# First remainders of gathered rows made on GpSimd, behind a later gather

## The chip, the cores and the metric

The kernel runs on the 8 cores of one Trainium2 chip, each with its own share of the users and all with the same program. The metric is the device time of the slowest core in microseconds. Engines are TensorE (PE; its weight loads are PEld), VectorE (DVE), ScalarE (ACT), GpSimd (POOL) and SyncE (SP).

## What is computed

The reference is a recommender with capsule routing over a user's history. There are 512 users (64 on each core), each with a sequence of 200 item numbers, and a table of one 128-element row per item.

- The rows of the items of a user are gathered from the table.
- In three steps they are routed to 4 capsules: a softmax over the capsules gives coefficients, the weighted sum of the rows goes through a 128x512 weight with a bias, and the result is squashed by its length. After the first two steps the capsules are projected back, and their products with the rows are added to the routing logits.
- An attention of the newest item over the 4 capsules makes one final vector per user.
- The scores are the products of that vector with every row of the table.

## The kernel before

**Tiles of rows.** Only items that change the result are gathered: each user has 64 slots, so a tile of 128 rows (`exact[:, n, 0, :]`, 128 x 128 f32) holds two users. A core has two groups of 32 users, and a group has 16 tiles, so there are 32 tiles, numbered n. A group's tiles form blocks of 4, 4, 4, 2 and 2 (`BLOCK_TILES`). A stage is written `name:group.block` or `name:group.step`: `first:1.4` is the stage `first` of the last block of group 1, tiles 30 and 31.

**GpSimd** issues one indirect DMA (gather) for each tile (L474), which fetches 128 rows of 512 bytes by `index`. Ahead of gather n it waits until tile n-2 has landed:

```python
for n in range(GROUPS * TILES):
    g, t = divmod(n, TILES)
    if n >= GATHERS_IN_FLIGHT:          # 2
        tile_landed(pool, n - GATHERS_IN_FLIGHT)
    nc.gpsimd.indirect_dma_start(...)
```

`rows_landed` has one semaphore more than `GATHERS_IN_FLIGHT`, used in turn.

**Three bf16 parts.** TensorE works on bf16. A row in f32 is split in three: the high half of the f32 word, the first remainder (row minus high half, `exact[:, n, 1, :]`) and the second remainder (first remainder minus its high half, `exact[:, n, 2, :]`). The stage `split_rest` (L693) makes the first remainder of a whole block on VectorE when all its tiles have landed, and `split_low` (L699) makes the second, also on VectorE.

**What follows from a block.** `first` (TensorE) adds up the rows of each user for step 0; for the last block of a group it reads the f32 rows and waits only for their landing, for the others it reads the three parts and waits for `split_low`. `turn` (TensorE) transposes the parts of a block, `turn_copy_even` (ScalarE) and `turn_copy_odd` (VectorE) copy them to `partsT`. A routing step of a group is then `capsules`, `high`, `mid`, `low`, `turn_back`, `back_copy`, `project` (TensorE, 48 matmuls over all 16 tiles), `add_parts`, `scale`, `peak`, `shift`, `exp`, `total`, `invert`, `coefs`, `coef_low`, `routes`, `sum`, and the same for the next step. At the end `score` multiplies with the table and `score_copy` and SP bring the result out.

**The order is written out by hand.** `ORDER_TEXT` lists all stages of both groups in one row. TensorE, VectorE and ScalarE each go through it and issue what is theirs in that order, each instruction behind the semaphores that it needs. So an instruction that waits holds up whatever stands behind it on its engine. Matmuls are all recorded at L899, transposes at L966 and L1009.

**The table.** SP loads 4 of 20 pieces of the transposed table (312.5 KB each) early, and the other 16 once tiles 30 and 31 have landed.

## Time and profile before

| | |
|---|---|
| median of 3 runs | 127.8 us (127.68 to 127.91) |
| the profiled execution | 128.53 us |
| its slowest core | core 4, span 127.0 us |
| spans of all cores | 120.7 to 127.0 us |
| TensorE / VectorE / ScalarE / GpSimd busy | 79.8 / 48.2 / 25.4 / 33.1 us |
| mean granted clock of TensorE, core 4 | 0.659 of full speed |
| the 32 gathers, core 4 | first starts at 13.16 us, last at 72.01 us |

The span is the time from the first to the last instruction of a core; the execution's own time is a little longer. Busy times say how much an engine works, not what the end waits for; for that the chain that ended last is followed, and on each engine the idle time ahead of an instruction with what ended it. Times in a timeline count from the span's start.

### The profile page before, as it was taken

The numbers are of one execution on the slowest core, as the hardware profiler recorded it, in microseconds if no ns is written. First come the engines' busy times: TensorE is split into PE (matmuls) and PEld (weight loads), VectorE is DVE, ScalarE is ACT, GpSimd is POOL, SyncE is SP. The second block draws the span as 40 slices with busy tenths as digits, with TensorE's granted clock in tenths as the row PEclk, the third lists the DMA queues.
The fourth block names the chain that finished last, engine by engine and source line by source line (L and its number), as shares of the span: only waits on it lengthen the run. The fifth ranks groups of instructions, "written<-read, shape, count | busy, mean of one in ns | idle before, by whom it ended". The sixth has DMA issues, their size and how long they took to land.

```text
span 127.0 us, 2634 instructions; the slowest of 8 cores (120.7 to 127.0 us)
## 1 busy us (share of the span) xinstructions
PE 79.8 (63%) x904; PEld 48.1 (38%) x904; DVE 48.2 (38%) x180; ACT 25.4 (20%) x78; POOL 33.1 (26%) x37
## 2 busy tenths in 40 slices
PE   0004993170911098864894968899979999589600
PEld 0004910150601094741733964493738253222100
DVE  1276040405131234476317234948453633301300
ACT  0153301021100024120012202403221235523100
POOL 0030605555546655643555400000000000000000
PEclk9999999655555555555555555555555599968975
DMA  3153841111101112102111109899970050513650
GB/s 100 15 164 123 275 164 36 26 41 41 45 22 41 41 41 41 43 25 44 39 45 25 26 24 239 192 290 288 314 295 14 0 217 5 219 68 145 257 111 9
DMA packets 6418, 13.17 MB, mean 104 GB/s; under 512 B 1264, under 2 KB 3056, under 8 KB 6400
## 3 DMA queue, kind: packets, MB, share of 16 engines
q1 hardware_dynamic: 5056, 9.65, 24.5%
q0 software_dynamic: 1056, 2.13, 6.9%
q10 hardware_dynamic: 288, 1.17, 2.7%
q8 instruction: 9, 0.15, 0.5%
q14 instruction: 9, 0.07, 0.3%
HBM read 9.75 MB, written 3.20 MB: 102 GB/s over the span
## 4 chain that ended last, share of the span: by engine, by line
DMA 35%; PE 27%; issue 16%; DVE 7%; POOL 4%; ACT 3%; SPq 0%; DVEq 0%; POOLq 0%; ACTq 0%
DMA exact<-in_table,index 32%; PE turned L899 10%; PE capsules_bank L899 8%; PE logits_ps L899 5%; POOL exact L474 4%; PE sums_bank L899 4%; DMA seq<-in_seq 3%; ACT outst L585 1%; DVE top L651 1%; DVE keys L653 1%; PE sums_bank L1009 1%; ACT squares L555 1%; PE turned L966 1%; ACT small L559 0%; SPq L439 0%
## 5 line engine op out<-in xcount | busy, mean ns | idle before, releaser
L474 POOL DMA_INDIRECT exact<-in_table,index x32 | 31.8, 994 | 32.7 <-DMA exact<-in_table,index 20.9
L693 DVE TENSOR_TENSOR exact<-exact 128x512 f32<-128x512 f32 (+1 forms) x10 | 5.9, 586 | 26.9 <-DMA exact<-in_table,index 26.7
L899 PE MATMUL turned<-tableT_sb,final 128*32 128x448 f32 (+1 forms) x112 | 15.4, 675 | 0.8 <-ACT final L579 0.5
L966 PE MATMUL turned<-ident,exact 128*128 128x128 bf16 x96 | 12.0, 308 | 5.1 <-DVE exact L699 5.0
L899 PE MATMUL sums_bank<-even_coef,exact 128*128 128x2 bf16 (+1 forms) x92 | 5.5, 183 | 14.4 <-DVE exact L699 7.8
L966 PEld LDWEIGHTS turned<-ident,exact 128*128 128x128 bf16 x96 | 9.8, 144 | 6.8 <-issue 6.6
L899 PEld LDWEIGHTS sums_bank<-even_coef,exact 128*128 128x128 bf16 (+1 forms) x92 | 5.3, 127 | 17.1 <-issue 17.0
L899 PE MATMUL logits_ps<-projT,partsT 128*128 128x24 bf16 x192 | 9.0, 218 | 0.6 <-issue 0.6
L899 PEld LDWEIGHTS logits_ps<-projT,partsT 128*128 128x128 bf16 x192 | 8.7, 122 | 1.9 <-issue 1.9
L535 ACT COPY partsT<-turned 128x384 f32<-128x384 f32 x8 | 3.8, 479 | 23.4 <-issue 13.6
L899 PEld LDWEIGHTS turned<-tableT_sb,final 128*32 128x32 f32 x112 | 3.9, 126 | 9.6 <-issue 9.5
L899 PE MATMUL capsules_bank<-consts,slot_item 128*64 128x32 f32 x4 | 0.4, 298 | 11.2 <-DVE slot_item L659 11.2
L585 ACT COPY outst<-turned 128x448 f32<-128x448 f32 (+1 forms) x11 | 5.8, 528 | 8.2 <-PE turned L899 8.1
L899 PEld LDWEIGHTS sums_bank<-coef_parts,exact 128*128 128x128 bf16 x192 | 5.5, 103 | 4.1 <-issue 4.0
L899 PE MATMUL sums_bank<-coef_parts,exact 128*128 128x16 f16 x192 | 5.7, 173 | 1.9 <-DVE coef_parts L790 1.9
L899 PE MATMUL capsules_bank<-w_gram,sums 128*32 128x256 f32 x48 | 6.0, 593 | 0.1
L699 DVE TENSOR_TENSOR exact<-exact 128x512 f32<-128x512 f32 (+1 forms) x10 | 5.8, 582 | 0.7 <-issue 0.2
L899 PE MATMUL capsules_bank<-masked_gram,masked_coef 1*32 1x256 f32 x48 | 5.8, 588 | 0.0
L707 DVE COPY partsT<-turned 128x384 f32<-128x384 f32 x8 | 4.4, 556 | 3.5 <-PE turned L966 3.5
L899 PE MATMUL logits_ps<-consts,small 128*128 128x128 f32 x8 | 3.0, 474 | 3.1 <-DVE products L722 3.1
L899 PEld LDWEIGHTS capsules_bank<-consts,slot_item 128*64 128x64 f32 x4 | 0.3, 207 | 11.2 <-issue 11.2
L811 DVE COPY outst<-turned 128x448 f32<-128x448 f32 x3 | 1.9, 625 | 6.7 <-PE turned L899 6.7
(116 smaller groups left out, 95.2 us busy)
## 6 DMA issues: line engine op xcount, KB each, us to landing
tableT_sb<-in_tableT SPq DMA_DIRECT2D x20, 312.5 KB
scores<-outst SPq DMA_DIRECT2D x12, 224.0 KB, 2.9
params<-in_params ACTq DMA_DIRECT2D x1, 834.5 KB, 5.6
exact<-in_table,index POOLq DMA_INDIRECT x32
scores<-outst SPq DMA_DIRECT2D x2, 218.5 KB, 4.3
consts<-in_consts ACTq DMA_DIRECT2D x1, 306.0 KB, 2.6
seq<-in_seq SPq DMA_DIRECT2D x2, 25.0 KB, 3.3
newest<-in_table,newest_index POOLq DMA_INDIRECT x1, 3.7
```

The lines of the kernel that those rows point to most:

```text
L474: nc.gpsimd.indirect_dma_start(out=exact[:, n, 0, :], out_offset=None, in_=table, in_offset=bass.IndirectOffsetOnAxis(ap=index[:, g, t:t + ...
L535: nc.scalar.copy(partsT[:, at:at + PAIR, :, :].rearrange("d t i s -> d (t i s)").bitcast(F32), turned[0][:, 0:PAIR * TURN_WORDS]).then_inc ...
L555: nc.scalar.activation(squares[g][:, :], caps_ps[g], ACT.Square, accum_out=s["square_sum"]).then_inc(squares_ready[g], 1)
L585: nc.scalar.copy(outst[g][:, at:at + size], score[scored % 2][:, 0:size]).then_inc(score_copied[scored % 2], 1)
L651: then(nc.vector.max(out=eight, in_=keys[:, :]))
L653: then(nc.vector.match_replace(out=keys[:, :], in_to_replace=eight, in_values=keys[:, :], imm_value=GONE))
L693: nc.vector.tensor_tensor(exact[:, here, 1, :], exact[:, here, 0, :], high_half(exact[:, here, 0, :]), ALU.subtract).then_inc(rest_ready, 1)
L699: nc.vector.tensor_tensor(exact[:, here, 2, :], exact[:, here, 1, :], high_half(exact[:, here, 1, :]), ALU.subtract).then_inc(low_ready, 1)
L707: nc.vector.tensor_copy(partsT[:, at:at + PAIR, :, :].rearrange("d t i s -> d (t i s)").bitcast(F32), turned[1][:, 0:PAIR * TURN_WORDS]).t ...
L811: nc.vector.tensor_copy(outst[g][:, at:at + size], score[scored % 2][:, 0:size]).then_inc(score_copied[scored % 2], 1)
L899: return nc.tensor.matmul(out_, lhsT, rhs, start=start, stop=stop, skip_group_check=True)
L966: last = nc.tensor.transpose(dst[:, j * P:(j + 1) * P], part(g * TILES + pair * PAIR + j // X_PARTS, j % X_PARTS), ident16[:, :])
```

## The change

`split_rest` disappears from `ORDER_TEXT` and from VectorE. GpSimd makes the first remainder itself, tile by tile instead of block by block: it issues gather n, then waits for the landing of tile n-3, makes its remainder, and goes on to gather n+1. The three last remainders follow behind the last gather. `GATHERS_IN_FLIGHT` is 3, so there are four `rows_landed` semaphores, and the wait ahead of a gather is gone. `split_low` waits for as many first remainders as there are tiles up to the end of its block; `rest_ready` counts tiles now.

```diff
-GATHERS_IN_FLIGHT = 2
+GATHERS_IN_FLIGHT = 3
...
-split_rest:0.0 masked:0.1 split_low:0.0 first:0.0 turn:0.0
+masked:0.1 split_low:0.0 first:0.0 turn:0.0
...
-turn_copy_odd:1.1 first:1.1 split_rest:1.2 mid:0.1 high:0.1 capsules:0.1 share_bias:1.0 low:0.1 split_low:1.2 one_plus:0.1 spread_bias:0.1 square:0.1 denominator:0.1 split_rest:1.3 first:1.0 turn_back:0.1
+turn_copy_odd:1.1 first:1.1 mid:0.1 high:0.1 capsules:0.1 share_bias:1.0 low:0.1 split_low:1.2 one_plus:0.1 spread_bias:0.1 square:0.1 denominator:0.1 first:1.0 turn_back:0.1
 log:0.1 first:1.2 length:0.1 split_low:1.3 turn:1.2 back_copy:0.1 inverse:0.1 project:0.1
-split_rest:1.4 turn_copy_even:1.2 sum:1.0 factor:0.1 first:1.3 add_parts:0.1
+turn_copy_even:1.2 sum:1.0 factor:0.1 first:1.3 add_parts:0.1
 split_low:1.4 first:1.4 turn:1.3 high:1.0 capsules:1.0 turn_copy_odd:1.2 spread_factor:0.1 scale:0.1 accumulate:0.1
...
             pool.wait_ge(index_ready, 1)
+            def split_rest(n):
+
+                tile_landed(pool, n)
+                nc.gpsimd.tensor_tensor(exact[:, n, 1, :], exact[:, n, 0, :], high_half(exact[:, n, 0, :]), ALU.subtract
+                                        ).then_inc(rest_ready, 1)
+
             for n in range(GROUPS * TILES):
                 g, t = divmod(n, TILES)
-                if n >= GATHERS_IN_FLIGHT:
-                    tile_landed(pool, n - GATHERS_IN_FLIGHT)
                 nc.gpsimd.indirect_dma_start(
                     out=exact[:, n, 0, :], out_offset=None, in_=table,
                     in_offset=bass.IndirectOffsetOnAxis(ap=index[:, g, t:t + 1], axis=0)
                 ).then_inc(rows_landed[n % len(rows_landed)], 16)
+                if n >= GATHERS_IN_FLIGHT:
+                    split_rest(n - GATHERS_IN_FLIGHT)
+            for n in range(GROUPS * TILES - GATHERS_IN_FLIGHT, GROUPS * TILES):
+                split_rest(n)
...
-                if stage == "split_rest":
+                if stage == "split_low":
+
                     b, here = g * BLOCKS + i, tiles_of(g, i)
-                    block_landed(dve, g, i)
-                    nc.vector.tensor_tensor(exact[:, here, 1, :], exact[:, here, 0, :], high_half(exact[:, here, 0, :]), ALU.subtract
-                                            ).then_inc(rest_ready, 1)
-                elif stage == "split_low":
-
-                    b, here = g * BLOCKS + i, tiles_of(g, i)
-                    dve.wait_ge(rest_ready, b + 1)
+                    dve.wait_ge(rest_ready, here.stop)
                     nc.vector.tensor_tensor(exact[:, here, 2, :], exact[:, here, 1, :], high_half(exact[:, here, 1, :]), ALU.subtract
                                             ).then_inc(low_ready, 1)
```

The ten `split_rest` entries leave the order in the same way; nothing else in it changes.

## Rows read from the trace of the kernel before

**Rows 1.** The page: slices of 3.18 us, busy tenths, TensorE's granted clock, transfers.

```profile
POOL 0030605555546655643555400000000000000000
PEclk9999999655555555555555555555555599968975
DMA  3153841111101112102111109899970050513650
```

**Rows 2.** The page: the chain that ended last, by line.

```profile
DMA exact<-in_table,index 32%; PE turned L899 10%; PE capsules_bank L899 8%; PE logits_ps L899 5%; POOL exact L474 4%; PE sums_bank L899 4%; DMA seq<-in_seq 3%; ACT outst L585 1%; DVE top L651 1%; DVE keys L653 1%; PE sums_bank L1009 1%; ACT squares L555 1%; PE turned L966 1%; ACT small L559 0%; SPq L439 0%
```

**Rows 3.** Groups of instructions: count, busy us, mean ns, idle before and its releasers.

```profile
L474 POOL DMA_INDIRECT exact<-in_table,index x32 | 31.8, 994 | 32.7 <-DMA exact<-in_table,index 20.9 <-issue 7.3 <-DVE index L666 4.5
...
L693 DVE TENSOR_TENSOR exact<-exact 128x512 f32<-128x512 f32 (+1 forms) x10 | 5.9, 586 | 26.9 <-DMA exact<-in_table,index 26.7
```

**Rows 4.** GpSimd's timeline: start us, duration us, instruction, idle before.

```profile
22.45 0.95 POOL L474 DMA_INDIRECT exact<-in_table,index  x1 [1.16 <-DMA exact<-in_table,index]
...
60.01 0.95 POOL L474 DMA_INDIRECT exact<-in_table,index  x1 [1.81 <-DMA exact<-in_table,index]
61.26 0.95 POOL L474 DMA_INDIRECT exact<-in_table,index  x1 [0.30 <-issue]
...
72.01 1.11 POOL L474 DMA_INDIRECT exact<-in_table,index  x1 [1.73 <-DMA exact<-in_table,index]
```

**Rows 5.** Core 4's chain in order of time: start us, us, what.

```profile
13.16 5.18 DMA exact<-in_table,index
...
21.73 0.72 issue
...
63.40 3.62 DMA exact<-in_table,index
...
72.01 2.84 DMA exact<-in_table,index
```

**Rows 6.** Groups again, and GpSimd's timeline: short instructions of both engines.

```profile
L786 DVE TENSOR_TENSOR coef<-exp_weights,total 128x128 f32<-128x128 f32 x4 | 1.1, 286 | 0.0
...
L624 DVE MEMSET tiny<- 128x1 f32 x1 | 0.1, 59 | 1.1 <-PEq L1151 1.1
...
0.52 0.10 POOL L1151 MEMSET const-float32-1.0<- 128x1 f32 x1
0.55 0.11 POOL L1151 MEMSET const-bfloat16-1.0<- 128x1 bf16 x1
```

**Rows 7.** Timeline of VectorE and GpSimd: remainders beside gathers.

```profile
30.60 0.94 POOL L474 DMA_INDIRECT exact<-in_table,index  x1 [0.30 <-issue]
30.65 0.69 DVE L699 TENSOR_TENSOR exact<-exact 128x512 f32<-128x512 f32 x1
...
37.62 0.69 DVE L699 TENSOR_TENSOR exact<-exact 128x512 f32<-128x512 f32 x1
37.71 1.42 POOL L474 DMA_INDIRECT exact<-in_table,index  x1 [0.30 <-issue]
...
68.77 0.69 DVE L699 TENSOR_TENSOR exact<-exact 128x512 f32<-128x512 f32 x1 [0.15 <-issue]
...
69.03 1.25 POOL L474 DMA_INDIRECT exact<-in_table,index  x1 [0.30 <-issue]
```

**Rows 8.** TensorE's timeline: from first:1.2 to first:1.4.

```profile
69.76 0.51 PE L899 MATMUL sums_bank<-even_coef,exact 128*128 128x2 bf16 x12
...
74.98 0.98 PE L899 MATMUL sums_bank<-even_coef,exact 128*128 128x2 f32 x4 [1.20 <-DMA exact<-in_table,index]
```

**Rows 9.** Spans of the cores, and core 3's chain.

```profile
core 3: 126.8 us, clock 0.684
core 4: 127.0 us, clock 0.659
...
13.41 6.26 DMA exact<-in_table,index
...
75.55 0.98 PE sums_bank L899 x4
```

More of the change, by code:

```diff
@@ L103 @@
 ORDER_TEXT = """
-split_rest:0.0 masked:0.1 split_low:0.0 first:0.0 turn:0.0
-newest_copy:0.0 newest:0.0 split_rest:0.1 split_low:0.1 turn_copy_even:0.0 turn_copy_odd:0.0 turn:0.1
-masked:0.0 turn_copy_even:0.1 turn_copy_odd:0.1 split_rest:0.2 first:0.1 split_low:0.2 share_masked:0.-1 share_bias:0.0 split_rest:0.3 turn_copy_even:0.2 split_low:0.3
-first:0.2 first:0.4 split_rest:0.4 turn:0.2 sum:0.0 turn_copy_odd:0.2 first:0.3 turn:0.3 capsules:0.0
+masked:0.1 split_low:0.0 first:0.0 turn:0.0
+newest_copy:0.0 newest:0.0 split_low:0.1 turn_copy_even:0.0 turn_copy_odd:0.0 turn:0.1
+masked:0.0 turn_copy_even:0.1 turn_copy_odd:0.1 first:0.1 split_low:0.2 share_masked:0.-1 share_bias:0.0 turn_copy_even:0.2 split_low:0.3
+first:0.2 first:0.4 turn:0.2 sum:0.0 turn_copy_odd:0.2 first:0.3 turn:0.3 capsules:0.0
 turn_copy_odd:0.3 turn_copy_even:0.3 split_low:0.4 mid:0.0 high:0.0 low:0.0 one_plus:0.0 turn:0.4
 turn_copy_odd:0.4 denominator:0.0 inverse:0.0 spread_bias:0.0 square:0.0 log:0.0 length:0.0
-turn_back:0.0 split_rest:1.0 back_copy:0.0 project:0.0 factor:0.0 spread_factor:0.0 add_parts:0.0 split_low:1.0 scale:0.0 turn_copy_even:0.4 peak:0.0 shift:0.0 exp:0.0 turn:1.0 total:0.0 share_masked:0.0 turn_copy_odd:1.0 invert:0.0 split_rest:1.1 turn_copy_even:1.0 coefs:0.0 coef_low:0.0
+turn_back:0.0 back_copy:0.0 project:0.0 factor:0.0 spread_factor:0.0 add_parts:0.0 split_low:1.0 scale:0.0 turn_copy_even:0.4 peak:0.0 shift:0.0 exp:0.0 turn:1.0 total:0.0 share_masked:0.0 turn_copy_odd:1.0 invert:0.0 turn_copy_even:1.0 coefs:0.0 coef_low:0.0
 turn_copy_even:1.1 split_low:1.1 share_masked:1.-1 routes:0.0 turn:1.1 share_bias:0.1 sum:0.1
-turn_copy_odd:1.1 first:1.1 split_rest:1.2 mid:0.1 high:0.1 capsules:0.1 share_bias:1.0 low:0.1 split_low:1.2 one_plus:0.1 spread_bias:0.1 square:0.1 denominator:0.1 split_rest:1.3 first:1.0 turn_back:0.1
+turn_copy_odd:1.1 first:1.1 mid:0.1 high:0.1 capsules:0.1 share_bias:1.0 low:0.1 split_low:1.2 one_plus:0.1 spread_bias:0.1 square:0.1 denominator:0.1 first:1.0 turn_back:0.1
 log:0.1 first:1.2 length:0.1 split_low:1.3 turn:1.2 back_copy:0.1 inverse:0.1 project:0.1
-split_rest:1.4 turn_copy_even:1.2 sum:1.0 factor:0.1 first:1.3 add_parts:0.1
+turn_copy_even:1.2 sum:1.0 factor:0.1 first:1.3 add_parts:0.1
 split_low:1.4 first:1.4 turn:1.3 high:1.0 capsules:1.0 turn_copy_odd:1.2 spread_factor:0.1 scale:0.1 accumulate:0.1
```

## The prediction, made before the changed kernel ran

> **What bounds the kernel now.** I read the page first. In the strip of slices the reader is to see GpSimd busy at about half from slice 6 to slice 22 (counted from 0) and at nothing after, and the transfers at a tenth or two over the same stretch: neither is full [rows 1]. The chain of the page says the same: the transfers into `exact` are 32% of the span, no other line over 10% [rows 2]. Then the groups of instructions: the 32 gathers keep GpSimd busy for 31.8 us and leave it idle for 32.7, of which 20.9 waiting for an earlier gather to land; VectorE's ten first remainders (L693) take 5.9 us and stand behind 26.9 us of waiting for landings [rows 3]. GpSimd's timeline gives the pace: gather 4 starts at 22.45, gather 31 at 72.01, 27 steps in 49.56 us, 1.84 us each. Two gathers that needn't wait for a landing start 1.25 us apart (60.01 and 61.26: 0.95 busy, 0.30 idle) [rows 4]. The chain in order of time shows why the pace is slower than 1.25: from the landing of the gather two back to the next start 0.72 us pass, and a gather takes 2.84 us, or 3.62, to land [rows 5]. So the stage goes by landing, not by GpSimd's work. Behind it TensorE starts the last block of sums at 74.98 [rows 8], and up to the end of the span at 127.0 [rows 9] 52.0 us of routing and scores follow.
>
> **What is removed.** The wait for the gather two back. Gather n now has to wait only for tile n-4, through the remainder ahead of it. At 1.25 us or more a step, four steps are 5.0 us, over the 3.62 us of the slow gather, so in steady state GpSimd finds its tile landed and waits for nothing. Only the first landing (5.18 us after the start, beside table pieces [rows 5]) stops it.
>
> **What is added: x.** Between two gathers GpSimd makes a remainder of 128x128; the period is 1.25 + x. No row shows GpSimd doing this. Lower bound: VectorE's tensor_tensor of 128x128 f32, 0.28 us. Upper bound: that plus a start from standstill as after a landing, 0.28 + 0.72 = 1.00. In between lie two readings: halfway from 0.28 to 0.28 plus the 0.30 gap, 0.43; and VectorE's 0.28 times the ratio of the two engines' memsets of one column (0.105 to 0.059 us, 1.78), 0.50 [rows 6]. The memsets of GpSimd start 0.03 us apart, which says that the 0.30 gap belongs to the gather and not to every instruction. I take **x = 0.45**, a period of 1.70. The Trainium skill (GPSIMD Engine Reference, section on performance versus the Vector engine) speaks against the change: it puts two-input elementwise work at 1.96 times VectorE's time. By it, an estimate, x would be 0.55 and the time about 2.8 us above my sum. No row here shows it.
>
> **Collisions.** Gathers of 0.95 us become 1.42 and 1.25 where one starts just behind the start of a remainder on VectorE (37.71 behind 37.62, 69.03 behind 68.77), but a gather that was first (30.60, the remainder at 30.65) isn't lengthened [rows 7]. Over all 32 gathers the excess is 31.8 - 32 x 0.95 = 1.4 to 1.5 us [rows 3], 0.076 for each of VectorE's 20 remainders, first and second. VectorE keeps ten, but GpSimd now has two instructions a period to be caught. I charge 10 x 0.076 x 2 = 1.5 us. This agrees in direction with the Trainium skill (SBUF — State Buffer, section on who interferes with whom), where a VectorE instruction with two SBUF inputs and a GpSimd instruction that reads SBUF shut each other out for an instruction's length. By that rule the remainder on GpSimd is exposed as well, and can in turn hold VectorE.
>
> **What is moved.** VectorE loses 5.9 us of work, which was hidden: it waited 26.9 us for landings ahead of it [rows 3]. In its queue those waits stood ahead of routing work of group 0 (`coefs:0.0` behind `split_rest:1.1`, `mid:0.1` behind `split_rest:1.2`). Group 0 gets that time back, but I count none of it, because the gathers stay the bound. What the change takes back is the lag. Tile n's remainder stands behind gather n+3, so `split_low` of a block waits for GpSimd to have issued three more gathers. For the block of tiles 24 to 27 that means: gather 30, then remainder 27, then `split_low` on VectorE, then on TensorE in its fixed order `first:1.2`, `turn:1.2`, `project:0.1`, `first:1.3`, and only then `first:1.4`. Queued behind that `split_low` on VectorE are `one_plus:0.1` and `denominator:0.1`; ScalarE and TensorE wait for them only later, under TensorE's 4.03 us. In before, that row of TensorE work ran from 69.76 to 73.78 (4.03 us) and then waited 1.20 us for the last landing [rows 8]. So now the last landing isn't what `first:1.4` waits for: from the start of gather 30 it is 0.95 (gather) + 0.45 (x) + 0.14 (signal, as from the landing at 74.85 to TensorE at 74.98) + 0.69 (`split_low`, L699) + 0.14 + 4.03 = 6.40 us. The last landing would be there at 1.70 + 2.84 = 4.54 after gather 30. SP's sixteen late table pieces wait for that last landing and fill the transfers in slices 24 to 29 [rows 1]; that landing moves forward by more than `first:1.4` does, so the scores find the pieces there as before. The four semaphores instead of three, and the shorter order, cost nothing.
>
> **The sum.** It is made on the core that comes out last, and that is core 3: its first gather starts at 13.41 and lands 6.26 us later, at 19.67; its `first:1.4` starts at 75.55; its span is 126.8 [rows 9]. The 4.03 us are core 4's.
> - Gather 4: 19.67 + 0.72 (start after a landing) + 0.45 = 20.84.
> - Gather 30: 20.84 + 26 x 1.70 = 65.04, with collisions 66.54.
> - `first:1.4`: 66.54 + 6.40 = 72.94, 2.6 us before 75.55. Span 126.8 - 2.6 = 124.2.
> - Core 4 in the same way: landing 18.34, gather 30 at 65.21, `first:1.4` at 71.61, 3.4 earlier; span 127.0 - 3.4 = 123.6.
>
> The tail of 51 to 52 us is left as it is. The slowest span falls from 127.0 to 124.2, by 2.8; the profiled execution took 128.53, so 125.7. Its time lies 0.7 above the median of 127.8 of the runs: **125.0 us** against that median. The slope is 28 us per us of x (26 periods, gather 4 and remainder 27), so x = 0.55 brings no gain.
>
> **Rivals.**
> - *GpSimd's remainder is as cheap as VectorE's* (x = 0.28): 28 x 0.17 = 4.8 less, 120.2. For: the memsets 0.03 apart. Against: each of them takes longer than VectorE's. 0.12.
> - *The remainder is merely dearer*, x 0.55 to 0.75: at 0.65, 28 x 0.20 = 5.6 more, 130.6. GpSimd's own work is then the bound. For: the ratio of 0.50 is of an instruction that reads nothing. 0.13.
> - *Slower, by a standstill*: the gather behind a remainder can't be prepared while the remainder runs and pays 0.72 where it paid 0.30. x = 0.87, 28 x 0.42 = 11.8 more, 136.8. It decides from a standstill of 0.10 us on. Against: gathers whose wait was met pay only 0.30. 0.10.
> - *Collisions at full price*: all ten `split_low` hit at 0.45, 3.0 beyond my 1.5: 128.0. For: GpSimd will be busy nearly all the time, so almost each is met by something. 0.12.
> - *The transfers set the pace themselves*: with more in flight each takes longer to land, and a step stays 1.84. Then gather 30 on core 3 is 20.84 + 26 x 1.84 = 68.68, `first:1.4` 75.08, 0.5 earlier, and core 4's gains 1.3: slowest span 126.5 instead of 127.0, 127.3. For: no stretch has over two in flight. Against: a pair lands as quickly as one. 0.08.
>
> **How the numbers follow.** The forecast itself (x 0.35 to 0.55, collisions about as charged) has 0.45; its own range is 122 to 127.5. The two rivals at the ends, 120.2 and 136.8, and the upper half of the dearer remainder lie outside or at the edge of what is kept: range 120.3 to 130.5. TensorE's granted clock, at 1.2 GHz from slice 8 to 31 and back near 2.4 GHz behind [rows 1], can come back sooner or later and is inside it. The bounds of x alone, 0.28 and 1.00, would give 120.2 and 140.4. Faster by over 0.2%, which is about what a measurement of this kernel can tell: 0.43 of the forecast's 0.45, 0.12 of the cheap case, 0.04 of collisions, 0.04 of the transfers' pace, 0.63. Within 0.2%: 0.07. Slower: 0.30.
>
> **What would show it.** Starts of neighbouring gathers 1.70 us apart with a remainder between them; GpSimd busy over 70% from slice 6 to 20 with next to no wait for a landing after the first; `first:1.4` behind `first:1.3` without idle time, near 72.9 on core 3. A gap of over 0.5 us ahead of gathers is the standstill, VectorE's remainders over 0.69 us the collisions, idle time until landings the transfers' pace. Wrong it would be above all by x.

## The result, and the profile after

The changed kernel took 126.30 us in its profiled execution, where the kernel before took 128.53. Over the undisturbed runs on one chip, two of the changed kernel's four, the ratio to before is **0.9891 [0.9862, 0.992]**: 1.1% faster, 1.4 us, half of the 2.8 us of the forecast. The medians over all runs hardly differ, 128.06 after and 127.85 before, since the other two took 129.61 and 131.10. Further down the same kernel runs on two more chips: 0.9668 [0.9593, 0.9743] and 0.9764 [0.9641, 0.9888]. So by these ratios the sign was right on all three chips, and the size lies between 1.4 and 4.3 us. Ratios use only runs in which no half of the cores (0 to 3 or 4 to 7) was more than 1% longer than the other at a lower clock; where a kernel below had next to none, the spans of both halves over all its runs are given.

The page after, slowest core (3): slices of 3.1 us, as in [rows 1].

```profile
POOL 0030747888988888888891000000000000000000
PEclk9999999655555555555557985555555579985995
DMA  2283970101111111211114989893000031521560
```

```profile
PE 35%; issue 16%; POOL 15%; DVE 12%; DMA 8%; another core or an unknown queue 4%; ACT 3%; DVEq 1%; SPq 0%; ACTq 0%; POOLq 0%
```

GpSimd is busy at seven to nine tenths where it was at half, and is done with its last remainder near 67 us where its last gather ended at 73; all transfers are 8% of the chain, where those into `exact` alone were 32% [rows 2]. The groups that answer to [rows 3], from the same core:

```profile
L478 POOL DMA_INDIRECT exact<-in_table,index x32 | 32.4, 1013 | 9.9 <-issue 5.0 <-DVE index L674 4.5 <-DMA exact<-in_table,index 0.3
L473 POOL TENSOR_TENSOR exact<-exact 128x128 f32<-128x128 f32 x32 | 13.2, 415 | 3.1 <-DMA exact<-in_table,index 2.6
```

The 20.9 us of waiting for landings are down to 2.9: 1.8 for the first tile, 0.8 for the last, and 0.3 that are the ordinary gap of 0.16 ahead of two gathers. GpSimd's timeline on core 4, as in [rows 4]: gather 4, remainder 1, and the end of the stage.

```profile
18.87 0.95 POOL L478 DMA_INDIRECT exact<-in_table,index  x1 [0.26 <-issue]
19.84 0.41 POOL L473 TENSOR_TENSOR exact<-exact 128x128 f32<-128x128 f32 x1
...
60.38 0.95 POOL L478 DMA_INDIRECT exact<-in_table,index  x1 [0.16 <-issue]
61.35 0.41 POOL L473 TENSOR_TENSOR exact<-exact 128x128 f32<-128x128 f32 x1
61.92 0.95 POOL L478 DMA_INDIRECT exact<-in_table,index  x1 [0.16 <-issue]
62.88 0.41 POOL L473 TENSOR_TENSOR exact<-exact 128x128 f32<-128x128 f32 x1
63.45 1.46 POOL L478 DMA_INDIRECT exact<-in_table,index  x1 [0.16 <-issue]
```

A step is 0.95 + 0.02 + 0.41 + 0.16 = 1.54 us. The remainder takes 0.41, but the gap ahead of the gather shrinks from 0.30 to 0.16, so x is 0.29 and not 0.45. Gather 30 is 43.05 us behind gather 4: 26 steps of 1.54 are 40.0, and the rest, 3.0 us, is gathers lengthened to 1.2 or 1.46. On core 3 gather 30 starts at 61.94. Every gather of core 4 that lasts 1.46 us starts 0.05 to 0.06 us behind the start of a `split_low` of four tiles (L702), and both that last 1.2 start as closely behind one of two tiles:

```profile
56.74 0.69 DVE L702 TENSOR_TENSOR exact<-exact 128x512 f32<-128x512 f32 x1 [2.13 <-POOL exact L473]
56.80 1.46 POOL L478 DMA_INDIRECT exact<-in_table,index  x1 [0.16 <-issue]
```

Now the place where the gain went. First core 3, then core 4: `project:0.0` on TensorE, and `add_parts:0.0` on VectorE, which waits for it.

```profile
48.25 2.25 PE L902 MATMUL logits_ps<-projT,partsT 128*128 128x24 bf16 x48 [0.56 <-ACT projT L573]
...
54.04 0.69 DVE L757 TENSOR_REDUCE step_logits<-logits_ps 128x128 f32<-128x512 f32 x1 [5.35 <-remote]
...
54.07 0.95 POOL L478 DMA_INDIRECT exact<-in_table,index  x1 [0.16 <-issue]
```

```profile
49.45 0.69 DVE L757 TENSOR_REDUCE step_logits<-logits_ps 128x128 f32<-128x512 f32 x1 [2.02 <-PE logits_ps L902]
```

On core 3 TensorE's 48 matmuls end at 50.50 by their records, and VectorE starts 3.5 us later; "remote" is where the trace finds no releaser. Cores 0 and 1 show the same (idle 4.3 and 6.8 us ahead of L757), cores 2 and 4 to 7 don't. I call this a late answer of TensorE. It isn't the only one on core 3: VectorE's `sum:0.1` (L715) starts at 65.03, 3.7 us behind the matmuls that it reads, and a copy of ScalarE (L543) at 65.10, 1.8 us behind its own. Of the waits (us in total, times, longest):

```profile
DVE sums L715 <- remote: 5.2, 1, 5.2
```

The last block of sums, as in [rows 8], and TensorE behind the `split_low:1.1` at 56.74: core 4 and then core 3. The row of ten matmuls is `first:1.3` (6) with `first:1.4` (4) right behind.

```profile
57.69 0.58 PE L969 MATMUL turned<-ident,exact 128*128 128x128 bf16 x4 [1.50 <-DVE exact L702]
...
67.96 1.17 PE L902 MATMUL sums_bank<-even_coef,exact 128*128 128x2 bf16 x10
```

```profile
72.02 0.75 PE L902 MATMUL sums_bank<-even_coef,exact 128*128 128x2 bf16 x10
```

Behind `first:1.4` core 3 has a pause that it did not have in the kernel before, between the 39th and the 40th of the 48 matmuls of a `sum`, with no releaser:

```profile
84.06 0.41 PE L902 MATMUL sums_bank<-coef_parts,exact 128*128 128x16 f16 x9 [2.06 <-issue]
```

Cores 4, 6 and 7 pause at the same matmul for 1.48, 1.21 and 1.21 us; in the kernel before cores 2 and 5 did, for 0.94 and 2.04. The cores, as in [rows 9]:

```profile
core 1: 123.9 us, clock 0.654
...
core 3: 124.7 us, clock 0.686
core 4: 121.2 us, clock 0.664
core 5: 117.3 us, clock 0.709
```

Core 4 has gained 5.8 us of span, core 5 9.6, core 3 only 2.1. Each run's time is that of its slowest core, and in all four runs that was core 3 or core 1.

### The profile page after: what moved, and what is told of

Same layout as the page of the kernel before. It is cut to its first block, busy times and chain, and to the rows that moved or that the text cites. A ratio compares the mean times of both kernels' runs of the same rounds, so it can differ in the third digit from the quotient of the medians.

```text
span 124.7 us, 2626 instructions; the slowest of 8 cores (117.3 to 124.7 us)
## 1 busy us (share of the span) xinstructions
PE 79.4 (64%) x904; PEld 47.1 (38%) x904; DVE 43.0 (34%) x170; ACT 25.4 (20%) x78; POOL 46.8 (38%) x69
## 3 DMA queue, kind: packets, MB, share of 16 engines
q0 software_dynamic: 1056, 2.13, 6.7%
## 4 chain that ended last, share of the span: by engine, by line
PE 35%; issue 16%; POOL 15%; DVE 12%; DMA 8%; another core or an unknown queue 4%; ACT 3%; DVEq 1%; SPq 0%; ACTq 0%; POOLq 0%
POOL exact L478 11%; PE turned L902 10%; PE capsules_bank L902 10%; PE logits_ps L902 7%; PE sums_bank L902 6%; DMA exact<-in_table,index 5%; POOL exact L473 4%; DMA seq<-in_seq 3%; PE turned L969 2%; DVE top L659 1%; DVE keys L661 1%; ACT squares L563 1%; DVE proj_rest L721 1%; PE sums_bank L1012 1%
## 5 line engine op out<-in xcount | busy, mean ns | idle before, releaser
L478 POOL DMA_INDIRECT exact<-in_table,index x32 | 32.4, 1013 | 9.9 <-issue 5.0
L969 PE MATMUL turned<-ident,exact 128*128 128x128 bf16 x96 | 11.3, 291 | 8.6 <-issue 4.7
L473 POOL TENSOR_TENSOR exact<-exact 128x128 f32<-128x128 f32 x32 | 13.2, 415 | 3.1 <-DMA exact<-in_table,index 2.6
L969 PEld LDWEIGHTS turned<-ident,exact 128*128 128x128 bf16 x96 | 9.0, 135 | 10.6 <-issue 10.3
L702 DVE TENSOR_TENSOR exact<-exact 128x512 f32<-128x512 f32 (+1 forms) x10 | 5.8, 585 | 19.9 <-POOL exact L473 19.9
L902 PE MATMUL sums_bank<-even_coef,exact 128*128 128x2 bf16 (+1 forms) x92 | 4.9, 178 | 10.5 <-DVE exact L702 8.3
L902 PEld LDWEIGHTS sums_bank<-even_coef,exact 128*128 128x128 bf16 (+1 forms) x92 | 4.6, 118 | 13.2 <-issue 13.1
L543 ACT COPY partsT<-turned 128x384 f32<-128x384 f32 x8 | 3.8, 478 | 22.0 <-PE turned L969 14.0
L757 DVE TENSOR_REDUCE step_logits<-logits_ps 128x128 f32<-128x512 f32 x4 | 2.8, 691 | 10.1 <-remote 5.3
L715 DVE TENSOR_REDUCE sums<-sums_bank 128x128 f32<-128x256 f32 x4 | 1.7, 426 | 9.7 <-remote 5.2
L577 ACT ACTIVATE expd<-shifted 128x128 f32<-128x128 f32 x4 | 1.2, 305 | 17.7 <-DVE shifted L774 17.7
```

The source lines that it names most:

```text
L473: nc.gpsimd.tensor_tensor(exact[:, n, 1, :], exact[:, n, 0, :], high_half(exact[:, n, 0, :]), ALU.subtract).then_inc(rest_ready, 1)
L478: nc.gpsimd.indirect_dma_start(out=exact[:, n, 0, :], out_offset=None, in_=table, in_offset=bass.IndirectOffsetOnAxis(ap=index[:, g, t:t + ...
L543: nc.scalar.copy(partsT[:, at:at + PAIR, :, :].rearrange("d t i s -> d (t i s)").bitcast(F32), turned[0][:, 0:PAIR * TURN_WORDS]).then_inc ...
L702: nc.vector.tensor_tensor(exact[:, here, 2, :], exact[:, here, 1, :], high_half(exact[:, here, 1, :]), ALU.subtract).then_inc(low_ready, 1)
L715: nc.vector.reduce_sum(sums[g][:, :].rearrange("d (k m) -> d m k", k=K), sums_ps[g].rearrange("d (i m k) -> d m k i", i=C_PARTS, k=K), axis=AX
L757: nc.vector.reduce_sum(step_logits[g][:, :].rearrange("p (t c) -> p t c", t=TILES), logits_ps[g][:, :].rearrange("p (t a c) -> p t c a", t ...
```

## The experiments

Chips are lettered, A being that of the result above; kernels of one letter ran on the same chip. "Halves" are the spans of cores 0 to 3 and of cores 4 to 7: of each half the median core, of that the median over all runs. The kernel before has 126.8 / 124.8 us on B, 126.3 / 124.0 on C, 126.8 / 123.9 on D, 126.2 / 125.7 on E and 124.3 / 126.1 on F.

**The pace alone (chip B).** The kernel before with

```
-GATHERS_IN_FLIGHT = 2
+GATHERS_IN_FLIGHT = 3
```

> The kernel before with one edit: a gather waits for the landing of the third gather before it instead of the second. VectorE keeps the remainders. Theory A (the time before went into waiting for landings; what GpSimd does beside is dear): the gathers come down from 1.84 us apart to 1.25 to 1.40, so gather 31 starts near 55 to 58 us on core 4 and first:1.4 lies behind group 0's chain on TensorE, near 65 to 67; time 0.96 to 0.98 of before, better than the changed kernel's 0.989. Theory B (moving the remainders off VectorE is what gave the time): 0.99 to 1.00 of before. Theory C (more gathers in flight disturb TensorE's stages on some cores, as on cores 0, 1 and 3 of the changed kernel): the pace falls as in A, but one or two cores still stall 3 us or more at project:0.0 and the time is 0.98 to 1.00.

Measured: 142.0 us median of 8 runs against 129.6; halves **137.5 / 114.2**. The pace alone gives cores 4 to 7 ten us, more than the whole change does, and takes ten from the others. Core 1's page and timeline, and two lines of the cores:

```profile
PE   0008976000000000099787898989998899958920
...
POOL 0022587777877771000000000000000000000000
```

```profile
23.05 1.14 PE L899 MATMUL capsules_bank<-newest,consts 64*128 64x128 f32 x4
...
46.81 0.56 DVE L707 COPY partsT<-turned 128x384 f32<-128x384 f32 x1 [20.21 <-remote]
...
52.07 0.94 POOL L474 DMA_INDIRECT exact<-in_table,index  x1 [0.35 <-issue]
...
58.44 0.37 ACT L539 COPY newest_rows<-capsules_bank 128x256 f32<-128x256 f32 x1 [37.85 <-issue]
```

```profile
core 1: 139.6 us, clock 0.656
...
core 6: 111.8 us, clock 0.709
```

GpSimd issues its gathers 1.21 us apart without a break up to 53.0. TensorE's transposes and its four matmuls for `newest` end at 24.2; VectorE gets to the turned block at 46.81, ScalarE to the newest rows at 58.44, 34 us late, and TensorE stands empty from 24.2 to 59.3. The trace books ScalarE's wait as "issue" and VectorE's as "remote": it finds no releaser for either. No wait for a landing falls into VectorE's 20 us here, but on core 0 of the same execution VectorE's wait for one is met at 27.57, while ScalarE waits until 31.07 for matmuls that ended at 26.83. What TensorE itself waits for isn't held up in that way: core 0's `first` starts at 40.35, 0.14 behind the end of the `split_low` that it waits for. TensorE itself, though, stands still on core 0 between single matmuls of `first`, from 40.6 to 60.7 us, ten times for 1.0 to 2.6 us and with no releaser:

```profile
PE sums_bank L899 <- issue: 18.6, 10, 2.6
```

So it isn't only its answers that come late. Theory C comes nearest, but the waits are in the first stage and not at `project:0.0`, on all of cores 0 to 3, and the time is 1.10 of before, which no theory had.

**The remainder two gathers behind (chip B).** In the changed kernel,

```
-GATHERS_IN_FLIGHT = 3
+GATHERS_IN_FLIGHT = 2
```

> The changed kernel with the remainder two gathers behind its tile instead of three. On an undisturbed core first:1.4 hangs on group 0's chain, which stands in the queues behind split_low:1.1, and that waits for the remainder of tile 23 behind gather 26. Theory A: the pace stays 1.54 us, the remainder of tile 23 comes one gather (1.5 to 1.7 us) earlier, first:1.4 comes 1.2 to 1.6 us earlier on cores 2, 4 to 7, and the time is about 0.980 of before. Theory B (GpSimd then waits for landings again, which take 2.6 us or more): the gathers go 0.1 to 0.3 us farther apart and the time is 0.99 to 1.01. Theory C (the slowest core is set by a stall of TensorE at project:0.0 that has nothing to do with the lag): most cores gain 1 us or more, the time stays 0.987 to 0.991.

Measured: 129.3 us median of 6 (before 129.6), halves 126.0 / 120.2. The changed kernel itself did not run on this chip, so the comparison with it is across chips. VectorE's wait at `split_low:1.1` on core 4 falls from 2.13 to 0.59 us, as theory A has it, but GpSimd now waits 5.0 us in front of its remainders for landings where it waited 1.2, and gather 31 on that core starts at 67.00 instead of 63.45. By its time this is theory B, but 2.6 of the 3.55 us are there at gather 4 (21.46 instead of 18.87): the lag of two waits for the first tile, 3.0 us, and the gathers behind it go as close as before. With VectorE and ScalarE still waiting up to 8.7 us for TensorE on cores 0, 1 and 3, nothing is won.

**Each remainder made twice (chip B).** In the changed kernel, ahead of the remainder that counts:

```
+                if n < 24:
+                    nc.gpsimd.tensor_tensor(spare[:, n, :], exact[:, n, 0, :], high_half(exact[:, n, 0, :]), ALU.subtract)
```

> The changed kernel, but the remainders of the first 24 tiles are made twice on GpSimd, the first time into a spare tile. This measures what a remainder costs the gathers: 0.41 us longer steps for 24 gathers. Theory A (GpSimd's pace sets when the last block can start): gathers about 1.95 us apart, gather 31 some 9 to 10 us later, time 1.05 to 1.07 of before. Theory B (a stall of TensorE on one core sets the end and covers part of GpSimd's work): 1.02 to 1.05.

Measured: 1.031 [1.0234, 1.0385], halves 128.7 / 129.2. Gathers are 1.88 us apart where no collision lengthens them (39.88 and 41.76 on core 4), so the second remainder costs 0.34; cores 4 to 7 are 7.7 to 9.3 us longer than with one (121.5 on chip F, 119.9 on C), about what 24 such steps give (8.2). Every us of GpSimd shows on those cores. On cores 0 to 3 it shows for less, and they are no longer the slower half: `add_parts:0.0` has no late answer on any core, and the one "remote" wait left is 7.5 us of ScalarE on core 1, for an early copy.

**Group 0 ahead of block 1.1 (chip B).** In the order of the changed kernel `split_low:1.1`, `turn:1.1`, its copies and `first:1.1` move behind `share_bias:0.1 sum:0.1 high:0.1 capsules:0.1 mid:0.1 low:0.1`:

```
-turn_copy_even:1.1 split_low:1.1 share_masked:1.-1 routes:0.0 turn:1.1 share_bias:0.1 sum:0.1
-turn_copy_odd:1.1 first:1.1 mid:0.1 high:0.1 capsules:0.1 share_bias:1.0 low:0.1 split_low:1.2 ...
+share_masked:1.-1 routes:0.0 share_bias:0.1 sum:0.1
+high:0.1 capsules:0.1 mid:0.1 low:0.1 split_low:1.1 turn:1.1 turn_copy_even:1.1 turn_copy_odd:1.1 first:1.1 share_bias:1.0 split_low:1.2 ...
```

> The changed kernel with one change of order: split_low:1.1, turn:1.1, its copies and first:1.1 stand behind group 0's share_bias:0.1, sum:0.1, capsules:0.1, high:0.1, mid:0.1 and low:0.1 instead of ahead of them, so group 0's chain no longer waits for the remainder of tile 23. Theory A: group 0's chain is 1.5 to 2 us earlier, first:1.4 then hangs on the landing of gather 31 (near 66 us) and comes 1 to 1.5 us earlier; time 0.978 to 0.985. Theory B (the work moved behind then delays turn_back:0.1 and project:0.1 as much): 0.988 to 0.995. Theory C (the slowest core's stall decides): undisturbed cores gain, the time stays within 0.003 of 0.989.

Measured: 0.9965 [0.9899, 1.0031], halves 124.8 / 120.9. `first:1.3` with `first:1.4` starts at 68.18 on core 4 (67.96 in the changed kernel) and 67.75 on core 6 (68.63): what group 0 gains ahead it gives back behind. By these starts it is theory B; the ratio's interval allows no choice, and cores 0, 1 and 3 have their late answers here too (3.4, 6.2 and 4.9 us idle ahead of L757).

**The changed kernel again (chip C).**

> The changed kernel itself, beside the three below on one chip. The theory that the four runs before left: while gathers start close behind each other, what cores 0 to 3 wait for from TensorE arrives late (in the kernel with the pace alone changed, gathers 1.21 us apart, up to 35 us; in the changed kernel, 1.54 us apart, 4 to 8 us on cores 0, 1 and 3; with the remainders made twice, 1.95 us apart, hardly at all), and cores 4 to 7 show nothing of it. By this theory: cores 4 to 7 at 117 to 122 us in every run, one of cores 0, 1, 3 at 124 to 128 us, and the time 0.985 to 1.00 of before. Rival (an accident of those runs): cores 0 to 3 and 4 to 7 alike, time near 0.97.

Measured: **0.9668** [0.9593, 0.9743], halves 122.2 / 119.9. In its profiled execution cores 1 and 3 have late answers at `add_parts:0.0` (4.2 and 5.0 us idle) and again behind it, cores 0, 2 and 4 to 7 none. The split of the halves is there, smaller than I expected, and the time is the rival's. One of the six runs took 141.5 us, with cores 2 and 3 at 133.9 and 139.9.

**The same spacing without the change (chip C).** The kernel before, three gathers in flight, and

```
+                    past = exact[:, n - GATHERS_IN_FLIGHT, 0, :]
+                    if n < 27:
+                        nc.gpsimd.tensor_tensor(spare[:, n - GATHERS_IN_FLIGHT, :], past, high_half(past), ALU.subtract)
```

> The kernel before with a gather waiting for the landing of the third before it, VectorE keeping the remainders, and GpSimd making 24 remainders a second time into a spare tile whose values nobody reads, so that its gathers start as far apart as in the changed kernel (1.54 us). Theory A (the spacing of the gathers decides, whoever makes the remainder that counts): the late answers of TensorE on cores 0 to 3 shrink from tens of us to 4 to 8 us, the slowest core from 139 to 124 to 130 us; time 0.97 to 1.01. Theory B (VectorE's remainders or the third gather in flight cause them): they stay at 20 us or more and the time at 1.05 to 1.10.

Measured: 128.6 us median of 8 (before 129.7), halves **125.0 / 117.8**. Spaced to 1.54 us, the longer half falls from 137.5 to 125.0 and the shorter one rises from 114.2 to 117.8 (on another chip). That is theory A. And cores 4 to 7 are 2.1 us shorter than in the changed kernel: on an undisturbed core the gain is the pace's. Whether the 2.1 us are the price of moving the remainder stays open, since here the last five gathers also go 1.21 to 1.25 us apart and not 1.54, which is 1.5 us by itself. Why cores 0 to 3 lose more here than in the changed kernel at the same step (the last five gathers have nothing between them) stayed open.

**A pause (chip C).** In the changed kernel, behind each gather and its remainder, and in a second version with the remainder two gathers behind as well:

```
+                nc.gpsimd.memset(spare[:, n:n + 1], 0.0)
```

> The changed kernel with a memset of one column on GpSimd behind each gather and its remainder (about 0.1 us and its gap), so gathers about 1.70 us apart instead of 1.54. Theory A (late answers of TensorE fall with the spacing): cores 0 to 3 lose their waits of 4 us and more and come level with cores 4 to 7; all cores near 122 to 125 us, since group 0's chain is 26 gathers long (26 times 0.1 to 0.16 us later); time 0.970 to 0.985. Theory B (their length doesn't depend on the spacing): every core later by 3 to 4 us; time 1.00 to 1.02.

> As the run before, with the remainder two gathers behind its tile instead of three, so tile 23's remainder comes one gather (1.7 us) earlier. Theory A: as the run before less 1.0 to 1.7 us, 0.960 to 0.975 of before. Theory B (GpSimd waits for landings at a lag of two): equal to the run before, or slower.

Measured: 127.8 us median of 6 with halves 121.7 / 120.5; and 0.9677 [0.9588, 0.9765], halves 122.9 / 121.1. GpSimd's timeline on core 4 shows that the edit was hardly one:

```profile
41.49 0.41 POOL L474 TENSOR_TENSOR exact<-exact 128x128 f32<-128x128 f32 x1
41.83 0.11 POOL L485 MEMSET spare<- 128x1 f32 x1
42.09 1.16 POOL L479 DMA_INDIRECT exact<-in_table,index  x1 [0.15 <-issue]
```

The memset starts 0.07 us before the remainder's record ends and puts the gather off by 0.03. Neither theory of the pause was tested. The second version is then little else than the changed kernel with a lag of two, and on the same chip its cores 4 to 7 take 121.1 against 119.9: that lag gains nothing. In the profiled execution of the first version a wait of core 1 for TensorE lasted 24.3 us, and its span was 142.9.

**Gathers that nobody waits for (chip D).** The kernel before, and behind its last gather

```
+            for n in range(24):
+                nc.gpsimd.indirect_dma_start(
+                    out=spare[0:P, n, :], out_offset=None, in_=table,
+                    in_offset=bass.IndirectOffsetOnAxis(ap=index[0:P, 1, n % TILES:n % TILES + 1], axis=0)
+                ).then_inc(spare_landed, 16)
+            pool.wait_ge(spare_landed, 16 * 24)
```

> The kernel before, unchanged up to its last gather; behind that, GpSimd issues 24 gathers more, one right behind the other (1.21 us apart, 29 us in all, about 73 to 102 us), into a spare tile that nobody reads. No engine waits for them. Theory A (gathers issued close behind each other by themselves delay what cores 0 to 3 wait for from TensorE): cores 4 to 7 stay within 2 us of before, cores 0 to 3 stand 5 to 30 us longer, with the long waits of VectorE and ScalarE for TensorE now in this stretch; time 1.04 to 1.25. Theory B (the late answers came from the third gather in flight in the first stage, or from its order of work): all cores within 2 us of before; time 1.00 to 1.015. Theory C (the cores 0 to 3 are slow in any kernel that is shorter): as B.

Measured: **159.6 us** against 130.1, halves 155.8 / 135.8. Core 0, TensorE's and ScalarE's and GpSimd's timeline:

```profile
75.13 0.99 PE L907 MATMUL sums_bank<-even_coef,exact 128*128 128x2 f32 x4 [1.40 <-DMA exact<-in_table,index]
...
90.44 0.19 ACT L551 COPY sums<-sums_bank 128x32 f32<-128x32 f32 x1 [18.98 <-remote]
...
90.77 1.08 PE L907 MATMUL capsules_bank<-w_gram,sums 128*32 128x256 f32 x8 [13.98 <-issue]
...
101.93 0.94 POOL L481 DMA_INDIRECT spare<-in_table,index  x1 [0.30 <-issue]
...
107.41 0.27 ACT L555 CAST proj_parts<-capsules_bank 128x128 bf16<-128x128 f32 x1 [16.79 <-remote]
```

TensorE ends `first:1.4` at 76.12, ScalarE copies the sums at 90.44: 14.3 us. TensorE ends `capsules:1.0` at 91.85, ScalarE takes them at 107.41: 15.6 us, and 4.5 us behind the end of the last gather. From there on none is late. In the kernel before the same two hand-offs take 0.1 us each. TensorE takes ScalarE's sums at once (90.77, 0.14 behind their end). Full transfers alone aren't the reason: the 16 table pieces fill them to nine tenths in the kernel before too [rows 1], with no late answer, and in the first stage of the pace alone they stand at one or two tenths.

Cores 4 to 7 have no late answer at all. They are longer for another reason: TensorE waits at `score` for a piece of the table (`turned<-tableT_sb,final` <- DMA `tableT_sb<-in_tableT`), 5.4, 12.7, 5.1 and 13.4 us on cores 4 to 7, where no core of the kernel before waits for one.

**The same with 64 rows each (chip D).** `0:P` becomes `0:64`.

> As the run before, with 64 rows in each of the 24 gathers more instead of 128. If the number of rows asked for per us is what delays TensorE's answers, and GpSimd needs as long for half the rows, cores 0 to 3 lose less than half of what they lose in the run before; if a gather's time falls with its rows (to about 0.6 us), the same loss over half the time; if the number of gather instructions counts, the same loss.

Measured: 159.6 us, halves 156.2 / 127.6. A gather of 64 rows keeps GpSimd busy for 0.91 us, one of 128 for 0.95, and cores 0 to 3 lose as much: on them it isn't the number of rows. On cores 4 to 7 half the rows cost 8 us less, and the waits for the table are down to 1.3 to 3.3 us: there it is the rows, or their bytes, in the way of the table.

**Arithmetic in their place (chip D).**

```
+            for again in range(3):
+                ...
+                for n in range(24):
+                    nc.gpsimd.tensor_tensor(spare[:, n, :], exact[:, n, 0, :], high_half(exact[:, n, 0, :]), ALU.subtract
+                                            ).then_inc(spare_made, 1)
```

> The kernel before, and behind the landing of its last gather GpSimd makes 72 remainders of 128 x 128 (three times 24) into a spare tile, one right behind the other: 72 times about 0.42 us, so 30 us of a GpSimd that computes and issues no transfer. Theory A (it is the issue of gathers that delays TensorE's answers): no core over 1.5 us longer than before, time 1.00 to 1.01. Theory B (any GpSimd that is busy without a break does it): cores 0 to 3 5 us or more longer, 1.04 and up.

Measured: 1.0083 [0.9983, 1.0183], halves 127.7 / 125.8. GpSimd busy without a break (72 remainders, mean 0.413 us) leaves TensorE's answers alone; what it costs, 1 to 2 us, isn't distinguishable from none. It is the gathers, and not a busy GpSimd.

**Gathers with the wait of before (chip D).** The 24 with `wait_ge` on the landing of the second before.

> As the run with 24 gathers more, but each waits for the landing of the second before it, as in the kernel before, so they go 1.3 to 1.9 us apart. Theory A (the spacing counts): cores 0 to 3 within 2 us of before, time 1.00 to 1.015. Theory B (any 24 gathers more do it): 5 us or more on cores 0 to 3, as in the run with no wait.

Measured: 146.2 us, halves 141.1 / 138.9, outside both theories, and no measure of either: they went 1.2 to 6.9 us apart, waiting for landings, so the last started at 131 to 136 us and set the spans itself. The last copies of scores ended at 118.6 to 127.3 us (in the kernel before, on chip A, at 115.0 to 120.8). Cores 1 and 2 had "remote" waits for TensorE, of 6.5 us and less than 3, the others none.

**Twelve of them (chip E)**, back to back and with the wait.

> The kernel before with 12 gathers more behind the last, one right behind the other (15 us, 73 to 88 us), awaited by nobody. With 24 of them cores 0 to 3 were 29 us longer, which is as long as those gathers lasted, and cores 4 to 7 12 us. Theory A (TensorE's answers are held as long as the stream lasts): 12 gathers cost cores 0 to 3 10 to 16 us and cores 4 to 7 0 to 6 us. Theory B (a loss that builds up with the number of gathers): under 8 us on cores 0 to 3.

> The same 12 gathers more, each waiting for the landing of the second before it, so about 2.8 us apart in this stretch (24 of them took to 137 us and set the span themselves; 12 end near 107). Theory A (the spacing decides): the last scores leave 0 to 3 us later than before on all cores, time 1.00 to 1.025. Theory B (the number decides): as the run with the 12 back to back.

Measured: back to back 144.2 us, halves 130.1 / **140.7**; with the wait 1.0298 [1.0115, 1.0481], halves 127.2 / 129.3. With the wait no core has a late answer. So the number of gathers doesn't decide. The spacing does, or how many are under way at a time, which goes with it: no run here separates the two. And on this chip it is cores 4 to 7 that lose. Core 5, back to back:

```profile
75.69 0.98 PE L907 MATMUL sums_bank<-even_coef,exact 128*128 128x2 f32 x4 [1.12 <-DMA exact<-in_table,index]
...
92.02 0.19 ACT L551 COPY sums<-sums_bank 128x32 f32<-128x32 f32 x1 [19.71 <-remote]
```

15.3 us from TensorE's last matmul to ScalarE, about the 14 us that the twelve gathers lasted. Against my expectation cores 2 and 3 also ran long in the profiled execution (140.0 and 139.0). They have no late answer, but wait for the table, core 2 for 10.8 us and core 3 for 9.2:

```profile
PE turned L907 <- DMA tableT_sb<-in_tableT: 10.8, 1, 10.8
```

The waiting gathers cost 2.6 us by the medians and 3.8 by the ratio, a little more than expected.

**A real pause (chips E and F).** The memset now has 96 columns; the second version has the remainder two gathers behind.

> The changed kernel with a memset of 96 columns behind each remainder on GpSimd (the memset of one column cost only 0.03 us a gather, since it overlapped the remainder); from that, about 0.1 to 0.2 us a gather, so gathers 1.65 to 1.75 us apart. Theory A (TensorE's answers come late by the spacing of the gathers; none is late at 1.95 us, 4 to 8 us are lost at 1.54 us): cores 4 to 7 later by 3 to 5 us than in the changed kernel (119.9 to 120.8 us), so at 123 to 125; cores 0 to 3 level with them; time 0.975 to 0.99 of before. Theory B (what is late comes by chance, whatever the spacing): cores 0 to 3 stay 2 us or more above cores 4 to 7.

> As the run before with the remainder two gathers behind its tile. Theory A: 1.5 us earlier than the run before on all cores: cores 4 to 7 at 121.5 to 123.5, the time 0.965 to 0.98 of before, the version with the least spread. Theory B: as the run before.

Measured on E: 0.9838 [0.9718, 0.9958], halves 123.1 / 124.2; and 0.9868 [0.9706, 1.0029], 123.7 / 123.7. No core of either profiled execution has a "remote" wait. Steps are 1.66 us (gathers at 40.55 and 42.21 on core 4), 0.12 more than without.

> The changed kernel beside its spaced version on one chip, since the spaced one so far ran only on a chip where the extra gathers held up cores 4 to 7 and not cores 0 to 3. Theory A (spacing): one half of the cores gains 4 us or more over before, the other half is 2 us or more behind it, with waits of 4 us and more of VectorE or ScalarE for TensorE. Theory B (chance): both halves alike, and like the spaced version.

> The spaced version (1.66 to 1.68 us between gathers) on the same chip as the changed kernel. Theory A: both halves within 1.5 us of each other near 123 to 124.5 us, no long waits for TensorE, and a smaller spread over the runs; its time within 1 us of the changed kernel's median, the changed kernel being the faster on the undisturbed half. Theory B: the same split between the halves as in the changed kernel.

Measured on F: the changed kernel **0.9764** [0.9641, 0.9888], halves 119.0 / 121.5, the spaced one 0.9776 [0.9653, 0.9898], halves 121.1 / 123.2. The waits of cores 5 and 7 in the changed kernel (us in total, times, longest):

```profile
DVE step_logits L757 <- remote: 6.5, 1, 6.5
...
DVE sums L715 <- remote: 3.4, 1, 3.4
```

```profile
DVE step_logits L757 <- remote: 5.0, 1, 5.0
ACT proj_parts L555 <- remote: 2.7, 1, 2.7
```

The other six cores have none, and in the spaced kernel no core has. Yet the halves stay 2.1 us apart in it (2.4 in the changed kernel, 1.8 in the one before), against my theory A: the long waits go with the spacing, the difference of the halves does not, and the spaced kernel's six runs hold one of 137.99 too. In time the pause costs what it gives back. No version here beats the changed kernel by what can be measured.

## Why the prediction was right in sign and wrong in size

- **What bounds the kernel** was read rightly: the wait for landings (20.9 us) set the pace, and went. The pace alone, without the move, gives the undisturbed half 10 us.
- **x.** Taken as 0.45, measured 0.29, at the lower bound of 0.28. The remainder itself takes 0.41; what I missed is that the gap ahead of a gather isn't the gather's own: it falls from 0.30 to 0.16 behind another instruction. The rival with x = 0.28 had the right pace and 0.12. The Trainium skill (GPSIMD Engine Reference, section on performance versus the Vector engine) gives 1.96 times VectorE's duration for a two-input instruction; the trace has 0.41 to 0.28, 1.45 times, and by the x of 0.55 that I had estimated from the page there would have been no gain. The measurement decides.
- **Collisions.** Charged 1.5 us; measured 26 steps less 26 times 1.54: 2.1 us on core 3 and 3.0 on core 4. The charge was 0.7 to 0.5 of it, and its working was wrong: I spread the price evenly over all instructions and doubled it for the remainder. What lengthens a gather is the `split_low` that starts just ahead of it, and these meet by the change's own order: a remainder's end releases `split_low` and, 0.16 us later, the gather. Up to gather 30 core 4 has five of 0.51 and two of 0.25, which is the 3.0. The rival of collisions at full price, with ten of 0.45, was nearer on this point.
- **Gather 30 on core 3**: forecast 66.54, measured 61.94. The 4.6 us are 1.1 from gather 4 (19.77, not 20.84), 4.2 from x, less 0.6 of collisions. With the path of 6.40 us behind it, this would have put `first:1.4` at 68.3 on core 3; it came at 72.3.
- **The step that failed** is "Group 0 gets that time back, but I count none of it, because the gathers stay the bound", and with it the path to `first:1.4` and the choice of one tail for all cores. From gather 30 to `first:1.4` I had 6.40 us, through remainder 27 and `split_low:1.2`. On core 5 the path is the forecast one: `split_low:1.2` starts at 63.97 behind remainder 27, TensorE waits for it, and `first:1.4` comes 5.7 us behind gather 30 (62.49 to about 68.2). On core 4 it is 6.4 (61.92 to about 68.3), but the trace's chain runs elsewhere: VectorE stands 2.13 us at `split_low:1.1` for remainder 23 and with it group 0's chain behind in its queue, up to `project:0.1` on TensorE, behind which `first:1.3` and `first:1.4` follow at once. So both paths are nearly equally long where nothing disturbs, and whatever delays group 0's chain then counts. On core 3 TensorE's answer at `project:0.0` is late, and `first:1.4` comes 10.4 us behind gather 30, at 72.3: 4.0 us more than the path's 6.40, where the gathers had given 4.6. In the kernel before, TensorE still waited for the last landing, 1.20 us on core 4 [rows 8] and 2.06 on core 3, so a part of such a delay would have been hidden. That the late answers grow with the gathers' rate is shown by the pace alone, the fillers and the extra gathers. That they took these 4.0 us on core 3 is read off a comparison with core 4, where gather 30 starts at the same time (61.92): `project:0.0` is 1.2 us later on core 3, `add_parts:0.0` 4.6, `capsules:0.1` behind the second late answer 5.1 (65.61 to 60.48), and `first:1.3` 4.1. No experiment takes the late answers alone out of this kernel.
- **Where the 1.4 us of the total are.** Up to `first:1.4` the errors had offset each other: forecast 72.94 on core 3, measured 72.3, 0.6 us earlier. What is missing comes behind it: the tail of core 3, left at 51.25, measured 52.4, 1.1 us more, and in it stands the pause of 2.06 us at 84.06. A further 0.8 us are arithmetic: I took 0.7 us off because the profiled execution before had lain that far above the median, and the profiled one after (126.30) lies no higher than the undisturbed runs (126.4). The rest, 0.1, is between span and execution.
- **Rivals.** No standstill (the gap is 0.16), no pace by transfers. The cheap remainder came true as to x, but not with its 120.2: that had the path of 6.40 behind it. None of the rivals had an engine that gets its answers late.
- **The tail** of 51 to 52 us was left as it is. It is 52.4 on core 3 (124.7 less 72.3), 52.9 on core 4 and 49.1 on core 5, with pauses of 2.06, 1.48 and none, and mean clocks over the whole span of 0.686, 0.664 and 0.709. What makes TensorE pause stays open; that it is always the same matmul, with transfers at nine tenths, would fit instructions that come late, which nothing here tested.
- **125.0 us** was thus a sum of errors that in part offset each other, and that it came as near as 1.4 us is luck: on the three chips the gain was 1.4, 4.3 and about 3.1 us (3.3%, 2.4% of 129.7 and 129.3).

## What to carry to other kernels

Where a stage goes by landings, first try the pace alone, and look at all cores: cores 4 to 7 came down by 10 us and the others rose by 10, which the slowest core's profile would have shown as plain loss. When gathers close behind each other run beside a chain of TensorE hand-offs, look for waits with no releaser behind TensorE's ended matmuls; some work of GpSimd's own between two gathers can then be a gain for the slower half of the cores, whatever it computes (137.5 to 125.0 us here). Look as well for bulk loads that the gathers delay. And before moving work behind a lag, ask which other chain stands in the queue behind the instruction that waits: it takes over as the bound as soon as the first one is relieved. And when a forecast is close, follow its terms one by one: here `first:1.4` was 0.6 us early, by two errors of 4.6 and 4.0 us.

## What the runs showed of the hardware that was not expected

- Indirect gathers issued 1.21 to 1.25 us apart hold back what VectorE and ScalarE wait for from TensorE: 14.3 and 15.6 us for two hand-offs during 24 gathers, 34 us once in the first stage. With 1.54 us VectorE or ScalarE stands idle for 4 to 8 us on some cores; with 1.66 no such wait was seen in three profiled executions, with 1.88 one, early on one core. GpSimd arithmetic does nothing of the kind (72 remainders, 1.0083 [0.9983, 1.0183]), and a landing was met and TensorE got its own inputs meanwhile (27.57 and 40.35 us, core 0 of the pace alone). TensorE itself paused too, ten times between single matmuls, 18.6 us in all. Through which resource stayed open, and so did whether the spacing counts or the number under way.
- On the cores without late answers the same 24 gathers delay the table: TensorE waits 5.1 to 13.4 us for a piece, with 64 rows each 1.3 to 3.3.
- The late answers come on one half of the cores: cores 0 to 3 on chips A to D (137.5 against 114.2, 155.8 against 135.8), cores 4 to 7 on E and F (140.7 against 130.1). Single executions have two neighbouring cores far longer (131.0 and 142.9; 133.9 and 139.9), in the kernel before too (132.3 and 139.0), and in the spaced one (135.2 and 136.3).
- A gather that starts 0.06 us behind a `split_low` of 128x512 on VectorE lasts 1.46 us and not 0.95, behind one of 128x256 1.19 to 1.20. No other gather of the changed kernel's stage lasts over 1.05.
- The number of rows isn't what keeps GpSimd busy: 0.91 us for 64 rows, 0.95 for 128.
- On GpSimd a one-column memset behind a remainder costs 0.03 us and one of 96 columns 0.12, though their records last 0.11 and 0.19: they start before the record of the instruction ahead has ended.
- Granted clock: on core 3 of the changed kernel slices 21 to 23 (counted from 0) stand at 0.7 to 0.9 among those of 1.2 GHz (first fence), behind six us in which TensorE was busy for 5.7; the kernel before had none between slices 8 and 31 [rows 1]. At the higher clock core 3's twelve transposes of `turn:1.2` take 0.83 us, at the lower core 4's take 1.44.
